# Gating weights split from their scaling, the two choices reordered, and a fourth place for the MLP's hidden products

### Which function is being tuned?

```python
def _gating(flat_hs, sim, gates, min_experts):
    logits = _normalize(flat_hs, -1) @ _normalize(sim, 0) - jax.nn.sigmoid(gates)
    gated = jax.nn.relu(logits)
    mask = (gated > 0).astype(gated.dtype)
    inactive = jnp.sum(mask, axis=1) == 0
    _, idx = jax.lax.top_k(logits, min_experts)
    onehot = jnp.sum(jax.nn.one_hot(idx, logits.shape[-1], dtype=gated.dtype), axis=1)
    put = inactive[:, None] & (onehot > 0)
    mask = jnp.where(put, 1.0, mask)
    masked = jnp.where(mask > 0, gated, -jnp.inf)
    return jax.nn.softmax(masked, axis=-1)
...
rw = _gating(n1.reshape(b * t, c), smha_sim, smha_gates, MIN_ATT).reshape(b, t, -1)
q = jnp.einsum('btc,ech,bte->bth', n1, q_proj, rw)
...
rw2 = _gating(n2.reshape(b * t, c), moe_sim, moe_gates, MIN_MOE).reshape(b, t, -1)
inter = jax.nn.gelu(jnp.einsum('btc,eci->btei', n2, w1), approximate=False)
moe_out = jnp.einsum('btei,eic,bte->btc', inter, w2, rw2)
```

### What was edited?

The weights' first bf16 part is written by the scaling itself and the second by the subtraction itself, next to the float32 result of each. In the similarity gatings the first choice is joined to the positive scores while the second is searched, and the second choice is taken with a countdown that is zero where no choice has to be put. Most of the additional steps aren't waited for. The MLP's fourth hidden product goes to the half of bank 0 that the spreading of odd steps uses later; products from the fifth on go round the three places as before, one place on.

```diff
--- before.py
+++ after.py
@@ -1658,13 +1658,15 @@
     return first
 
 
-def split_weights(m, step, rw, parts, rest):
+def scale_and_split(m, step, rw, factor, parts, rest):
 
 
     nc = m.nc
-    step(nc.vector.tensor_copy(parts[:, :, 0, :], rw))
+    factor = factor.unsqueeze(2).broadcast_to(list(rw.shape))
+    nc.vector.tensor_tensor(parts[:, :, 0, :], rw, factor, ALU.mult)
+    step(nc.vector.tensor_tensor(rw, rw, factor, ALU.mult))
+    nc.vector.tensor_tensor(parts[:, :, 1, :], rw, parts[:, :, 0, :], ALU.subtract)
     step(nc.vector.tensor_tensor(rest, rw, parts[:, :, 0, :], ALU.subtract))
-    step(nc.vector.tensor_copy(parts[:, :, 1, :], rest))
     nc.vector.tensor_tensor(parts[:, :, 2, :], rest, parts[:, :, 1, :], ALU.subtract).then_inc(m.gt.split, 1)
 
 
@@ -1774,7 +1776,7 @@
         self.std, self.lg, self.gated, self.mask, self.rw = take(nblk), take(KE), take(KE), take(KE), take(KE)
         self.mx, self.top, self.put = take(nblk), take(nblk), take(nblk)
         self.parts = take(NPART * KE // 2).bitcast(BF16).rearrange("p (k a e) -> p k a e", k=nblk, a=NPART)
-        self.rest, self.top_tmp = take(KE), take(6 * KE)
+        self.rest, self.top_tmp = take(KE), take(5 * KE + 2 * nblk)
         if kept is not None:
             self.rw = kept
 
@@ -1805,6 +1807,7 @@
     def on_vector(self, dve):
         m, nc, g, gt = self.m, self.m.nc, self.m.gt, self.gt
         call, nblk = gt.call, gt.nblk
+        KE = nblk * E
         std, lg, gated, mask, rw, mx, top, put = (self.std, self.lg, self.gated, self.mask, self.rw, self.mx, self.top,
                                                   self.put)
         ke = lambda v: v.rearrange("p (k e) -> p k e", e=E)
@@ -1813,25 +1816,39 @@
         step = m.dve.on(dve)
         dve.wait_ge(g.act_out, 2 * call + 1)
         step(nc.vector.tensor_scalar(std, std, 1e-12, None, ALU.max))
+        rstd = std.rearrange("p (s j) -> p s j", j=gt.blks).unsqueeze(3).broadcast_to([P, gt.pieces, gt.blks, E])
         step(nc.vector.reciprocal(std, std))
-        rstd = std.rearrange("p (s j) -> p s j", j=gt.blks).unsqueeze(3).broadcast_to([P, gt.pieces, gt.blks, E])
         step(nc.vector.tensor_tensor(sje(lg), by_token(m, gt)[:, :, :, 0:E], rstd, ALU.mult))
         step(nc.vector.tensor_tensor(ke(lg), ke(lg), self.gates.unsqueeze(1).broadcast_to([P, nblk, E]), ALU.subtract))
         step(nc.vector.tensor_reduce(mx, ke(lg), AX.X, ALU.max))
-        step(nc.vector.tensor_scalar(top, mx, 0.0, None, ALU.max))
+
+        part = lambda i: ke(self.top_tmp[:, i * KE:(i + 1) * KE])
+        chosen, rest, order, countdown, second = (part(i) for i in range(5))
+        low, pick = (self.top_tmp[:, 5 * KE + i * nblk:5 * KE + (i + 1) * nblk] for i in range(2))
+        every = m.countdown[:, :].unsqueeze(1).broadcast_to([P, nblk, E])
+        nc.vector.tensor_scalar(top, mx, 0.0, None, ALU.max)
+        nc.vector.tensor_scalar(put, mx, 0.0, None, ALU.is_le)
+        step(nc.vector.tensor_tensor(order, ke(lg), over(mx), ALU.is_equal))
         nc.vector.scalar_tensor_tensor(out=ke(gated), in0=ke(lg), scalar=0.0, in1=over(top), op0=ALU.max,
                                        op1=ALU.subtract).then_inc(g.act_in, 1)
-        nc.vector.tensor_scalar(put, mx, 0.0, None, ALU.is_le)
-        chosen = top_two(m, step, ke(lg), mx, self.top_tmp)
-
-        step(nc.vector.tensor_tensor(chosen, chosen, over(put), ALU.mult))
-        step(nc.vector.scalar_tensor_tensor(out=ke(mask), in0=ke(lg), scalar=0.0, in1=chosen, op0=ALU.is_gt, op1=ALU.max))
+        step(nc.vector.tensor_tensor(order, order, every, ALU.mult))
+        nc.vector.tensor_tensor(countdown, over(put), every, ALU.mult)
+        step(nc.vector.tensor_reduce(pick, order, AX.X, ALU.max))
+        step(nc.vector.tensor_tensor(second, order, over(pick), ALU.is_equal))
+        nc.vector.scalar_tensor_tensor(out=chosen, in0=ke(lg), scalar=0.0, in1=second, op0=ALU.is_gt, op1=ALU.max)
+        step(nc.vector.scalar_tensor_tensor(out=rest, in0=second, scalar=NEG, in1=ke(lg), op0=ALU.mult, op1=ALU.add))
+        step(nc.vector.tensor_reduce(low, rest, AX.X, ALU.max))
+        step(nc.vector.tensor_tensor(order, rest, over(low), ALU.is_equal))
+        step(nc.vector.tensor_tensor(order, order, countdown, ALU.mult))
+        step(nc.vector.tensor_reduce(pick, order, AX.X, ALU.max))
+
+        step(nc.vector.scalar_tensor_tensor(out=second, in0=order, scalar=0.5, in1=over(pick), op0=ALU.max, op1=ALU.is_equal))
+        step(nc.vector.tensor_tensor(ke(mask), chosen, second, ALU.max))
         dve.wait_ge(g.act_out, 2 * call + 2)
         step(nc.vector.tensor_tensor(rw, rw, mask, ALU.mult))
         step(nc.vector.tensor_reduce(mx, ke(rw), AX.X, ALU.add))
         step(nc.vector.reciprocal(mx, mx))
-        step(nc.vector.tensor_tensor(ke(rw), ke(rw), over(mx), ALU.mult))
-        split_weights(m, step, ke(rw), self.parts, ke(self.rest))
+        scale_and_split(m, step, ke(rw), mx, self.parts, ke(self.rest))
 
 
 def ffn_columns(m, name):
@@ -2288,11 +2305,18 @@
 
         self.up = [m.bank[2][:, 0:SUP], m.bank[2][:, SUP:2 * SUP], m.bank[1][:, SUP:2 * SUP]]
         self.UPS_FIRST = self.GELUS_FIRST + 1
+        self.SHIFT = 4
         assert NSUP == 2
         filled = [c for c in range(self.STEPS) if c % 3 < 2]
         self.up_at = {c: self.UPS_FIRST + i for i, c in enumerate(filled[:self.STEPS - self.UPS_FIRST])}
         self.gelu_at = {c: self.GELUS_FIRST + i for i, c in enumerate(filled[:self.STEPS - self.GELUS_FIRST])}
 
+    def place(self, c):
+
+        if c == self.SHIFT - 1:
+            return self.wB[1]
+        return self.up[(c if c < self.SHIFT else c - self.SHIFT) % len(self.up)]
+
     def acc(self, s):
         return self.m.bank[3][:, s * SUP:(s + 1) * SUP]
 
@@ -2320,11 +2344,11 @@
 
         def hidden(c):
             s, e = divmod(c, E)
-            if c >= len(up):
-                pe.wait_ge(z.gelu, c - len(up) + 1)
+            if c >= self.SHIFT:
+                pe.wait_ge(z.gelu, c - (len(up) if c >= self.SHIFT + len(up) else self.SHIFT) + 1)
             if c % E == 0:
                 pe.wait_ge(z.n_low, s + 1)
-            three_passes(m, up[c % len(up)], *m.f_parts("w1", e), sup(self.n_high, s), sup(self.n_low, s), True,
+            three_passes(m, self.place(c), *m.f_parts("w1", e), sup(self.n_high, s), sup(self.n_low, s), True,
                          True).then_inc(z.up, 1)
 
         def start_sums(s):
@@ -2344,6 +2368,8 @@
                     wait_weights(m, pe, gating.gt, s)
                 if c >= 2:
                     pe.wait_ge(z.scaled, c - 1)
+                if c == 1:
+                    pe.wait_ge(z.gelu, self.SHIFT)
                 spread(m, wB[c % 2], e, s).then_inc(z.spread, 1)
                 if c in self.up_at:
                     hidden(self.up_at[c])
@@ -2362,13 +2388,13 @@
             self.take_low(self.m.nc.gpsimd, d, self.z.low_odd)
 
     def on_scalar(self, act):
-        m, nc, z, up, gating, XB = self.m, self.m.nc, self.z, self.up, self.gating, self.XB
+        m, nc, z, gating, XB = self.m, self.m.nc, self.z, self.gating, self.XB
 
         def activate(c):
             if c >= GELUS:
                 act.wait_ge(z.scaled, c - GELUS + 1)
             act.wait_ge(z.up, c + 1)
-            nc.scalar.activation(self.gelu[:, c % GELUS, :], up[c % len(up)], ACT.Gelu).then_inc(z.gelu, 1)
+            nc.scalar.activation(self.gelu[:, c % GELUS, :], self.place(c), ACT.Gelu).then_inc(z.gelu, 1)
 
         gating.start_on_scalar(act, self.half_normed)
         nc.scalar.preload_act_table(ACT.Gelu)
@@ -2917,8 +2943,7 @@
         step(nc.vector.tensor_reduce(total, ke(rw), AX.X, ALU.add))
         step(nc.vector.tensor_scalar(total, total, 1e-6, None, ALU.add))
         step(nc.vector.reciprocal(total, total))
-        step(nc.vector.tensor_tensor(ke(rw), ke(rw), total.unsqueeze(2).broadcast_to([P, gt.nblk, E]), ALU.mult))
-        split_weights(m, step, ke(rw), self.parts, ke(self.rest))
+        scale_and_split(m, step, ke(rw), total, self.parts, ke(self.rest))
 
 
 def expert_sums(m, tmp, norm, gating):
```

### Where does the old version spend its time?

How to read it: one execution, slowest core, us unless ns; L and a number is a source line. 1 busy time by engine, 2 the same in 40 slices (tenths; PEclk the granted TensorE clock), 3 DMA queues, 4 the chain that set the end, 5 groups by cost and what they waited for, 6 DMA issues and landing times. The chain is left out here.

```text
span 538.7 us, 10481 instructions; the slowest of 8 cores (532.9 to 538.7 us)
## 1 busy us (share of the span) xinstructions
PE 471.8 (88%) x3623; PEld 301.6 (56%) x3623; DVE 420.1 (78%) x918; ACT 368.4 (68%) x687; POOL 238.8 (44%) x376
## 2 busy tenths in 40 slices
PE   2826999999999999998899899889789788888897
PEld 2521443444444444445788574767655677767786
DVE  2599899999999889466787638777689799994443
ACT  3762788888889879776532556586378489984841
POOL 4246777677567997640000000004103488981400
PEclk9965899999999999999999999999999889999999
DMA  6046754745350000300000000000270000000000
GB/s 153 5 114 183 226 171 113 216 134 131 84 130 1 4 1 2 119 2 2 0 1 0 2 0 2 0 1 1 85 273 2 0 1 1 1 2 1 0 1 10
DMA packets 9732, 29.29 MB, mean 54 GB/s; under 512 B 2512, under 2 KB 3536, under 8 KB 9296
## 3 DMA queue, kind: packets, MB, share of 16 engines
q1 hardware_dynamic: 7948, 26.20, 16.3%
q10 hardware_dynamic: 1348, 1.90, 1.3%
q0 software_dynamic: 384, 0.53, 0.4%
HBM read 23.38 MB, written 5.24 MB: 53 GB/s over the span
## 5 line engine op out<-in xcount | busy, mean ns | idle before, releaser
L1211 DVE CUSTOM_DVE_ANT_0 attention_arena<-bank,attention_arena 128x1024 f32<-128x1024 f32 x128 | 150.2, 1221 | 10.3 <-PE bank L1061 8.1
L1238 ACT ACTIVATE attention_arena<-bank 128x512 f32<-128x512 f32 x256 | 138.8, 593 | 27.3 <-PE bank L1074 17.9
L983 POOL TENSOR_TENSOR attention_arena<-attention_arena 128x256 f32<-128x256 f32 x128 | 76.7, 614 | 34.5 <-DVE attention_arena L1211 32.9
L1135 PE MATMUL bank<-attention_arena 128*32 128x256 f32 x1024 | 81.8, 391 | 0.3
L2314 POOL TENSOR_TENSOR scaled_low<-ffn_tile,scaled_high 128x512 fp32r<-128x512 f32 x8 | 10.3, 1292 | 135.4 <-ACT scaled_high L2384 135.4
L115 PE MATMUL bank<-ident 128*128 128x128 f32 x484 | 62.6, 281 | 0.1
L115 PEld LDWEIGHTS bank<-ident 128*128 128x128 f32 x484 | 59.7, 197 | 2.3 <-issue 1.3
L2843 POOL TENSOR_TENSOR mixer_arena<-mixer_arena 128x1536 f32<-128x1536 f32 x15 | 51.6, 3445 | 6.7 <-ACT mixer_arena L2771 6.7
L1135 PEld LDWEIGHTS bank<-attention_arena 128*32 128x32 f32 x1024 | 20.2, 108 | 37.8 <-ACT attention_arena L1238 27.4
L1061 PE MATMUL bank<-attention_arena 64*128 64x512 bf16 x128 | 27.1, 421 | 14.1 <-DMA attention_arena<-k_parts 9.8
L1110 PE MATMUL bank<-attention_arena 51*128 51x256 bf16 x384 | 37.7, 274 | 1.3 <-DVE attention_arena L1167 0.5
(11 more groups left out here) (420 smaller groups left out, 993.5 us busy)
## 6 DMA issues: line engine op xcount, KB each, us to landing
late<-exp_w SPq DMA_DIRECT2D x1, 4694.5 KB, 16.8
ffn_tile<-ffn_w SPq DMA_DIRECT2D x2, 1536.0 KB, 7.8
attention_arena<-q_parts SPq DMA_DIRECT2D x16, 96.0 KB
ffn_tile<-q_parts SPq DMA_DIRECT2D x16, 96.0 KB
attention_arena<-before_folded SPq DMA_DIRECT2D x8, 144.0 KB
attention_arena<-q_folded SPq DMA_DIRECT2D x7, 144.0 KB
attention_arena<-after_folded SPq DMA_DIRECT2D x7, 144.0 KB
att_tile<-att_w SPq DMA_DIRECT2D x1, 908.0 KB, 9.3
```

Source lines behind the costliest of these rows:

```text
L983: nc.gpsimd.tensor_tensor(own(k), own(k), t.rowmax[:, k % 32:k % 32 + 1].broadcast_to([P, 2 * P]), ALU.subtract).then_inc(z.lowered, 1)
L1135: mm = nc.tensor.matmul(pv[32 * h:32 * (h + 1), :], t.vstat[g % 2][:, j, h, :], t.probsT[:, b % PROBS, h // 2, h % 2, :], start=(s == 0), ...
L1211: nc.vector.tensor_tensor_reduce(weighted(k), score[k % 2][:, :], t.decay[:, start:start + T], 1.0, NEG, ALU.mult, ALU.max, t.rowmax[:, k ...
L1238: nc.scalar.activation(t.probsT[:, b % PROBS, e].rearrange("p q t -> p (q t)"), tiles[tile_of(b, e) % 3], ACT.Exp).then_inc(z.emptied, 1)
```

### How long did it take before?

| what | before |
|---|---|
| median of 3 runs | 539.89 us (539.39 to 540.13) |
| the profiled execution's own time | 540.54 us |
| its span, slowest core (core 3) | 538.7 us |
| PE busy | 471.8 us (88%) |
| DVE busy | 420.1 us (78%) |
| ACT busy | 368.4 us (68%) |
| VectorE chain, first gating | 255.05 to 261.99 us |
| VectorE chain, MLP gating | 350.06 to 357.01 us |
| VectorE chain, last gating, from its reduction | 502.89 to 508.41 us |

### Faster or slower?

The edit hardly moved the run time (-0.39%).

The changed kernel took 537.98 us in the median of 7 runs, the kernel before 539.39 us beside it. Over the undisturbed runs (5 and 7) the ratio is 0.9961, interval 0.9947 to 0.9975: 2.1 us less (1.35 to 2.9). The forecast was 538.8 us, with 538.0 to 539.7 as its range. Executions in which a die ran at a lower clock are left out of the ratios (the others are called undisturbed here), and as there were many in the later comparisons, their intervals are wide and the reading goes by the stages of each core.

What follows compares the result with a forecast made beforehand. The prediction took TensorE's waits at the gatings, for VectorE's small steps or the first GELU, as the bound: 0.56 + 0.45 + 0.1 = 1.1 us off 539.9 us gives 538.8 us, range 538.0 to 539.7.

Steps and rivals of the forecast that it cites:

- First gating: First similarity gating: TensorE waits for VectorE's last step, so the whole 0.56 us cut from the chain is on the path.
- MLP gating, size: MLP gating: one product (0.69 us) goes ahead of the GELU wait, GELUs come 0.19 us later; 0.45 us taken.
- MLP gating, reason: MLP gating: the 0.5 us earlier turn needs the shorter VectorE chain, whose old end at 357.01 would otherwise bind.
- Last gating: Last gating: only the splitting changes; TensorE is filled with products, so roughly 0.4 us gained on VectorE give 0.1 us.
- Total: Whole kernel: the three gatings' gains sum to 1.1 us, 539.9 to 538.8 us, and should last to the end.
- The way to slower: Similarity gatings: unchained steps cost a full 0.26 us, chains gain only 0.08 us, and the fourth place gives nothing; about 540.1 us.
- The other half: MLP gating, in the way to slower: GELUs, 0.19 us late, hold the eighth product, so the fourth place gives nothing.

### Why the forecast had the two similarity gatings right in size and the total too small

- **Main cause.** The kernel became faster because TensorE turns the weights earlier in two of the three gatings. From VectorE's start to the turn, the first gating went from 7.00 to 6.43 us and the MLP gating from 7.53 to 7.08 us, alike within 0.04 us in three executions of the changed kernel and on all 8 cores of each. The 88.0 us between the two are the same in every kernel, so nothing is given back there. That is about 1.03 us of the measured 2.1 us.
- **First gating.** Forecast: five dependent vector steps go, cheap unchained ones come, 0.56 us shorter and all of it on the path. Measured 0.57 us, and again 0.57 us with the new vector steps alone in place.
- **MLP gating, size.** Forecast: with the fourth place one product goes ahead of the wait for the first GELU, Exp comes 0.19 us later, 0.5 us in net, taken as 0.45 us. Measured 0.45 us: with the new vector steps in, the fourth place takes the gating from 7.73 to 7.07 us, 0.66 us, and the later Exp costs 0.20 us.
- **MLP gating, reason.** Forecast: the shorter vector chain is needed for that. This is the step of the mechanism that failed. With the fourth place alone, and the old chain, the gating took 6.99 us, 0.08 us less than with both. The old chain's end then does bind TensorE's turn, but earlier than the GELUs do when they come 0.2 us later for the new steps' sake. The forecast's own figures said so: a turn 0.5 us before 357.58 us lies at 357.08 us, behind the old chain's end at 357.01 us. With the new vector steps alone the gating took 7.73 us, 0.20 us longer than before: the input of Exp waits for the comparison that was put ahead of it. The fourth place alone is worth 0.54 us there, and the new steps on top of it take 0.08 us back.
- **Last gating.** Forecast: VectorE gains about 0.4 us and TensorE, full of products, passes on 0.1 us. VectorE gained 0.5 us, TensorE nothing (6.13 us from the gating's start to the turn in both). With only this part of the change in place the kernel's time was 0.9994 of before (0.9934 to 1.0054), and the mean span of its undisturbed cores 0.05 us less (-0.21 to 0.34).
- **Total.** Forecast: 1.1 us off 539.9 us. The stages gave 1.03 us, yet 537.98 us was measured, 0.02 us below the range, and the ratio says 2.1 us. The step that failed is taking the stages' gain for that of the slowest core, with every unchanged stage put at no difference. Of the 0.8 us between forecast and measurement 0.5 us are the starting value: the kernel before took 539.39 us beside the changed one, not 539.9. Beyond that, the unchanged stages didn't come out alike: in the means over the cores of the first two traces they gave 0.87 us ahead of the first gating and 0.19 us with the mixer. The slowest core also draws the arrival of its first input (5.1 to 8.1 us within two executions) and a mixer of 143.0 or 144.8 us. In those two traces 2.27 us of the 3.3 us between the slowest cores had arisen before the first changed instruction. In a later execution of the same changed kernel a core started its first gating at 255.3 us, later than any of before. A range of 538.0 to 539.7 did not leave room for that.
- **The way to slower.** If every unchained step cost a full 0.26 us, the chains would have gained 0.08 us. They cost 0.14 to 0.15 us, so this did not come. The other half, the GELUs 0.2 us late, did come, and took back 0.08 us of what the fourth place gives and not all of it.
- **Open.** Undisturbed executions of the whole program lie 1.9 us apart in their means, 0.9 us more than the stages explain. Over all recorded cores at an undisturbed clock the difference is 1.5 us (1.2 to 1.8), 0.5 us more than the stages; with the fourth place alone it is 0.9 us, with the last gating's part alone nothing. So the greater part of the excess can be chance, but probably not all of it. No stretch of the eight traces shows a difference of its own beyond the scatter (0.3 us in the mean before the first gating, 0.2 us in the mixer), so its cause stays open.

### What carries over to other kernels?

When one engine waits for a chain of tiny steps, count the dependent ones and let every step whose result is needed later run unchained behind another; but keep the step that another engine waits for in front, as a comparison put ahead of it here cost 0.20 us where that engine's work was on the path. When a change has two parts in one stage, ask what each gives alone: here one place in PSUM gave all of the MLP gating's gain. For gains near 0.2% on eight cores, compare each core's stretch between two events around the change rather than the slowest cores' totals: here the stretch repeated within 0.04 us, the total of undisturbed executions within 1.2 to 1.6 us. The spans recorded for all cores of many runs, at one level of the clock, then show whether the total moved by as much as the stretches.

### What did the runs show of the hardware?

- Two VectorE instructions with no wait between them start 0.14 to 0.15 us apart when the first has 64 elements and 0.07 to 0.08 us apart when it has 8, against 0.25 to 0.26 us with a wait at 64. The Trainium skill, "VectorE: DVE Perf Modes", section "The DRAIN you can't avoid", has the wait on a semaphore cost nothing between copies, since the next instruction is held until the pipeline is empty. For these tiny steps the trace disagrees by 0.11 us for each, and the measurement decides.
- ScalarE's change of tables for GELU starts at 349.36 us in the changed kernel and takes 1.28 us; the first GELU starts at 350.65. The Trainium skill, "ScalarE: Activation LUTs", section "What ACT_TABLE_LOAD costs", gives about 1283 ns for the load and a further 1380 ns of draining. The trace agrees on the first; in place of the second it shows 0.02 us between Exp and the load and 0.01 us between the load and the GELU.
- In all eight profiled executions the first input reaches some cores at 4.9 to 6.1 us and others at 6.5 to 8.1 us, mostly one of each in neighbouring cores. Over the 64 cores, one whose input comes 1 us later starts its first gating, some 246 us on, 1.1 us later (correlation 0.88).
- A granted clock of 0.89 over 30 us of the mixer, against 1.00, goes with 1.8 us more on a core (144.8 for 143.0 us); both occur in one execution on cores that came there at the same time. From 360 to 500 us, 27 cores with a granted clock of 0.98 took 144.5 to 144.9 us and 20 with 1.00 took 143.0 to 143.1 us.
